# An LSTM step on one core: the forget gate summed first, the cell update as one scan

## What was changed

The forget gate of both halves gets a PSUM bank of its own (`f_ps`, two blocks deep), and its products come first in a step, so that it is complete after 19 of the 48 products. One sigmoid on ACT takes both halves, and one DVE product f*c (`kept`) follows. The gates i and g of half 0 are complete after 26 products, those of half 1 after 36. One tanh writes them into every fourth element of a buffer laid out in four slots per state, and one scan per half over that buffer (state = (in0 + state) * in1) leaves the new cell in the fourth slot. The output gate becomes a sigmoid, which ACT issues between the tanh of cell half 0 and that of half 1; the state becomes a plain product. The bank of the forget gate is cleared in four pieces per block by DVE. The linear layer, the transposed input and the transposed residual share one bank. The factors of two move: the weights of i are halved, and the others are left whole.

```diff
-        ifg_ps = [[pb(f"ifg_ps{q}{h}", [P, 4, BT, N]) for h in HALVES] for q in range(2)]
-        o_ps = [pb(f"o_ps{q}", [P, 2 * KC, BT, N]) for q in range(2)]
...
+        ig_ps = [[pb(f"ig_ps{q}{h}", [P, 4, BT, N]) for h in HALVES] for q in range(2)]
+        f_ps = pb("f_ps", [P, 2 * KC, BT, N])
+        o_ps = [pb(f"o_ps{q}", [P, 4, BT, N]) for q in range(2)]
+        side_ps = pb("side_ps", [P, 512])
...
+        def slot(scan, i):
+            return scan[..., i:SLOTS * N:SLOTS]
...
             def step(n, s):
                 t, q, r = n * BT + s, n % 2, s % 2
+                act.wait_ge(f_summed, t)
+                nc.scalar.activation(forget[r][:], f_ps[:, KC * q:KC * q + KC, s, :], ACT.Sigmoid,
+                                     scale=unscale_reg).then_inc(forget_ready, 1)
                 for h in HALVES:
-                    act.wait_ge(gates_ready[h], t)
-                    nc.scalar.activation(tg[r][h][:, 0:3, :], ifg_ps[q][h][:, 0:3, s, :], ACT.Tanh,
-                                         scale=unscale_reg).then_inc(tg_ready[h], 1)
+                    act.wait_ge(ig_summed[h], t)
+                    nc.scalar.activation(slot(scan_in[r][:, h], 2), ig_ps[q][h][:, 0:2, s, :], ACT.Tanh,
+                                         scale=unscale_reg).then_inc(ig_ready[h], 1)
+                act.wait_ge(c_ready[0], t + 1)
+                nc.scalar.activation(tc[r][0][:], slot(cells[1 - r][:, 0], 3), ACT.Tanh, scale=0.5).then_inc(tc_ready[0], 1)
                 act.wait_ge(o_summed, t)
-                nc.scalar.activation(to[r][:], o_ps[q][:, 0:KC, s, :], ACT.Tanh, scale=unscale_reg)
-                for h in HALVES:
-                    act.wait_ge(c_ready[h], t + 1)
-                    nc.scalar.activation(tc[r][h][:], tg[1 - r][h][:, 3, :], ACT.Tanh,
-                                         scale=0.5).then_inc(tc_ready[h], 1)
+                nc.scalar.activation(so[r][:], o_ps[q][:, 0:KC, s, :], ACT.Sigmoid, scale=unscale_reg).then_inc(so_ready, 1)
+                act.wait_ge(c_ready[1], t + 1)
+                nc.scalar.activation(tc[r][1][:], slot(cells[1 - r][:, 1], 3), ACT.Tanh, scale=0.5).then_inc(tc_ready[1], 1)
                 side(n, s)
...
+            def kept(t):
+
+                r = t % 2
+                dve.wait_ge(forget_ready, t + 1)
+                if t > 0:
+                    for h in HALVES:
+                        dve.wait_ge(c_ready[h], t)
+                nc.vector.tensor_tensor(slot(scan_in[r][:, :, 0], 3), forget[r][:], slot(cells[r][:], 3),
+                                        ALU.mult).then_inc(kept_ready, 1)
+
             def cell(t, h):
 
                 r = t % 2
-                dve.wait_ge(tg_ready[h], t + 1)
-                nc.vector.scalar_tensor_tensor(out=uv[r][h][:], in0=tg[r][h][:, 0:2, :], scalar=1.0,
-                                               in1=tg[r][h][:, 2:4, :], op0=ALU.add,
-                                               op1=ALU.mult).then_inc(uv_ready[h], 1)
-                dve.wait_ge(uv_ready[h], t + 1)
-                nc.vector.scalar_tensor_tensor(out=tg[1 - r][h][:, 3, :], in0=uv[r][h][:, 1, :], scalar=0.5,
-                                               in1=uv[r][h][:, 0, :], op0=ALU.mult,
-                                               op1=ALU.add).then_inc(c_ready[h], 1)
+                dve.wait_ge(ig_ready[h], t + 1)
+                dve.wait_ge(kept_ready, t + 1)
+                nc.vector.tensor_tensor_scan(cells[1 - r][:, h], scan_in[r][:, h, 0], scan_in[r][:, h, 1], 0.0,
+                                             ALU.add, ALU.mult).then_inc(c_ready[h], 1)
 
             def hidden_hi(t, h):
 
                 r, w = t % 2, (t + 1) % WIN
+                if h == 0:
+                    dve.wait_ge(so_ready, t + 1)
                 dve.wait_ge(tc_ready[h], t + 1)
-                nc.vector.scalar_tensor_tensor(out=H_hi[h][:, w, w, :], in0=to[r][:, h, :], scalar=1.0, in1=tc[r][h][:],
-                                               op0=ALU.add, op1=ALU.mult).then_inc(hi_made[h], 1)
+                nc.vector.tensor_tensor(H_hi[h][:, w, w, :], so[r][:, h, :], tc[r][h][:], ALU.mult).then_inc(hi_made[h], 1)
...
+            def zero_forget(n, piece):
+
+                w = KC * P // 4
+                dead = f_ps[:, KC * (n % 2):KC * (n % 2) + KC].rearrange("p k t s -> p (k t s)")
+                nc.vector.memset(dead[:, piece * w:(piece + 1) * w], 0.0).then_inc(f_zeroed, 1)
...
             def step(n, s):
                 t = n * BT + s
+                kept(t)
+                if 0 < n < NB - 1 and s < 4:
+                    zero_forget(n + 1, s)
                 for h in HALVES:
                     cell(t, h)
...
                 pe.wait_ge(hi_made[0], t)
-                hi_products(0, 0)
-
-                pe.wait_ge(tg_ready[1], t)
+                for h in HALVES:
+                    hi(F, h, 0)
+                    low_weight(F, h, 0)
+                for gate in (G, I):
+                    hi(gate, 0, 0)
+                for gate in (G, I):
+                    low_weight(gate, 0, 0)
+                pe.wait_ge(ig_ready[1], t)
                 if first:
-                    pe.wait_ge(rescaled[1], 1)
-                hi_products(0, 1)
+                    pe.wait_ge(ig_rescaled[1], 1)
+                for gate in (G, I):
+                    hi(gate, 1, 0)
                 if first:
                     pe.wait_ge(hi_ready[1], 1)
                     pe.wait_ge(lo_ready[1], 2)
                 pe.wait_ge(hi_made[1], t)
-                hi_products(1, 0)
+                for h in HALVES:
+                    hi(F, h, 1)
+                    low_weight(F, h, 1)
+                hi(G, 0, 1)
                 pe.wait_ge(lo_made[0], t)
-                products(0, 0, H_lo, wh_hi)
-                products(0, 1, H_lo, wh_hi, [0])
+                for h in HALVES:
+                    lo(F, h, 0)
                 pe.wait_ge(lo_made[1], t)
-                products(1, 0, H_lo, wh_hi).then_inc(gates_ready[0], 1)
-                products(0, 1, H_lo, wh_hi, [1, 2])
-                hi_products(1, 1)
-                products(1, 1, H_lo, wh_hi).then_inc(gates_ready[1], 1)
+                lo(F, 0, 1)
+                lo(F, 1, 1).then_inc(f_summed, 1)
+
+                hi(I, 0, 1)
+                for gate in (G, I):
+                    low_weight(gate, 0, 1)
+                for gate in (G, I):
+                    lo(gate, 0, 0)
+                lo(G, 0, 1)
+                lo(I, 0, 1).then_inc(ig_summed[0], 1)
```

More of the change, by code:

```diff
@@ L84, in lstm_modulated_residual @@
         ones = sb("ones", [1, P])
+        first_sigmoid = sb("first_sigmoid", [1, P])
         chunk_max = sb("chunk_max", [P, KC])
@@ L116, in lstm_modulated_residual @@
         o_sb = sb("o_sb", [P, 2, D])
-        tg = [[sb(f"tg{q}{h}", [P, 4, N]) for h in HALVES] for q in range(2)]
-        to = [sb(f"to{q}", [P, KC, N]) for q in range(2)]
-        uv = [[sb(f"uv{q}{h}", [P, 2, N]) for h in HALVES] for q in range(2)]
+        SLOTS = 4
+        scan_in = [sb(f"scan_in{q}", [P, KC, 2, SLOTS * N]) for q in range(2)]
+        cells = [sb(f"cells{q}", [P, KC, SLOTS * N]) for q in range(2)]
+        forget = [sb(f"forget{q}", [P, KC, N]) for q in range(2)]
+        so = [sb(f"so{q}", [P, KC, N]) for q in range(2)]
         tc = [[sb(f"tc{q}{h}", [P, N]) for h in HALVES] for q in range(2)]
@@ L126, in lstm_modulated_residual @@
         H_lo = [sb(f"H_lo{h}", [P, WIN, WIN, N], F16) for h in HALVES]
-        ifg_ps = [[pb(f"ifg_ps{q}{h}", [P, 4, BT, N]) for h in HALVES] for q in range(2)]
-        o_ps = [pb(f"o_ps{q}", [P, 2 * KC, BT, N]) for q in range(2)]
[L132 to L138, removed]
+        ig_ps = [[pb(f"ig_ps{q}{h}", [P, 4, BT, N]) for h in HALVES] for q in range(2)]
+        f_ps = pb("f_ps", [P, 2 * KC, BT, N])
+        o_ps = [pb(f"o_ps{q}", [P, 4, BT, N]) for q in range(2)]
+        side_ps = pb("side_ps", [P, 512])
+        y_ps = side_ps[:, 0:D]
+        xT_ps = side_ps[:, D:D + KC * P]
+        r_ps = side_ps[:, D:D + KC * P]
+        free_ps = ig_ps[1][1][:].rearrange("p a t s -> p (a t s)")
+        condT_ps = free_ps[:, 0:KC * N].rearrange("p (k s) -> p k s", k=KC)
+        max_row_ps = free_ps[0:1, P:2 * P]
+        max_all_ps = free_ps[:, 2 * P:2 * P + 1]
         x_loaded = [sem(f"x_loaded{q}") for q in range(2)]
@@ L166, in lstm_modulated_residual @@
         h0_ready = sem("h0_ready")
-        first_summed = [sem(f"first_summed{h}") for h in HALVES]
+        first_f_summed = sem("first_f_summed")
+        first_ig_summed = [sem(f"first_ig_summed{h}") for h in HALVES]
         first_o_summed = sem("first_o_summed")
-        rescaled = [sem(f"rescaled{h}") for h in HALVES]
+        f_rescaled = sem("f_rescaled")
+        ig_rescaled = [sem(f"ig_rescaled{h}") for h in HALVES]
         o_rescaled = sem("o_rescaled")
-        wx_doubled = [sem(f"wx_doubled{k}") for k in range(KC)]
+        wx_halved = [sem(f"wx_halved{k}") for k in range(KC)]
```

(216 more changed lines are left out.)

31 lines of the change are left out of this document (12 added, 19 removed).

## The computation

```python
def step(carry, xw_t):                 # xw_t: x @ Wx + b
    prev_h, prev_c = carry
    a = xw_t + prev_h @ Wh             # Wh: 256 x 1024
    i = jax.nn.sigmoid(a[:, :H])
    f = jax.nn.sigmoid(a[:, H:2 * H])
    o = jax.nn.sigmoid(a[:, 2 * H:3 * H])
    g = jnp.tanh(a[:, 3 * H:])
    next_c = f * prev_c + i * g
    next_h = o * jnp.tanh(next_c)
    return ((next_h, next_c), next_h)
...
    x = x + _L0_cond_ref(x, cond_1024, L0_cond_Wx, L0_cond_Wh, L0_cond_b)
    x = x + _L1_cond_ref(x, cond_1024, L1_cond_weight)
# _L1: d = rsqrt(sum((y*scale)^2 * weight^2) + EPS); out = ((Efou * y*scale) @ weight) * d
```

## Baseline

| what | value |
|---|---|
| time, median of 3 (lowest to highest) | 520.34 us (520.3 to 521.94) |
| the profiled execution: time | 519.28 us |
| the profiled execution: span | 517.5 us |
| PE busy | 470.6 us (91%), 13145 products |
| DVE busy | 369.0 us (71%), 2734 instructions |
| ACT busy | 241.1 us (47%), 1354 instructions |
| granted TensorE clock, mean | 0.998 |
| chain that ended last | PE 60%, DVE 27%, ACT 7%, issue 5% |

### Its profile

The page is one execution under the profiler, slowest core; times in us unless marked ns, Lnnn a source line. Parts: engine busy times, 40 slices in busy tenths (PEclk is TensorE's granted clock), DMA queues, the critical chain, the costliest instruction groups (busy, mean ns, idle before and its releaser), DMA issues.

```text
span 517.5 us, 30580 instructions
## 1 busy us (share of the span) xinstructions
PE 470.6 (91%) x13145; PEld 413.0 (80%) x13145; DVE 369.0 (71%) x2734; ACT 241.1 (47%) x1354; POOL 7.4 (1%) x19
## 2 busy tenths in 40 slices
PE   8889999989999899999989999899999989999885
PEld 6878878878788788878878788788878878788774
DVE  6687677776777777677776777777677776777775
ACT  3545454454444545454454544545454454544442
POOL 5000000000000000000000000000000000000000
PEclk9999999999999999999999999999999999999999
DMA  6000000000000000000000000000000000000000
GB/s 214 14 4 4 3 25 4 3 25 4 23 4 24 4 4 25 3 25 3 4 25 4 23 5 23 4 4 25 3 24 5 3 24 4 13 4 14 3 4 23
DMA packets 5656, 8.53 MB, mean 16 GB/s; under 512 B 624, under 2 KB 5008, under 8 KB 5520
## 3 DMA queue, kind: packets, MB, share of 16 engines
q1 hardware_dynamic: 5360, 6.44, 4.1%
q10 hardware_dynamic: 160, 0.14, 0.1%
HBM read 4.48 MB, written 2.10 MB: 13 GB/s over the span
## 4 chain that ended last, share of the span: by engine, by line
PE 60%; DVE 27%; ACT 7%; issue 5%; DVEq 0%
PE ifg_ps L722 44%; DVE tg L410 11%; DVE uv L406 9%; ACT tg L291 7%; DVE H_hi L418 6%; PE o_ps L722 5%; PE ifg_ps L642 4%; PE y_ps L658 2%; PE o_ps L642 2%; PE turn_ps L623 1%; PE o_ps L779 1%; PE turn_ps L662 1%; DVE chunk_max L365 0%; PE ifg_ps L652 0%; PE ifg_ps L772 0%
## 5 line engine op out<-in xcount | busy, mean ns | idle before, releaser
L722 PE MATMUL ifg_ps<-H_hi,wh_hi 128*128 128x32 f16 x3060 | 195.5, 177 | 41.2 <-DVE H_hi L418 38.3
L722 PEld LDWEIGHTS ifg_ps<-H_hi,wh_hi 128*128 128x128 f16 x3060 | 147.2, 96 | 94.4 <-DVE H_hi L418 93.5
L291 ACT ACTIVATE tg<-ifg_ps 128x24 f32<-128x24 f32 x510 | 97.4, 191 | 217.1 <-PE ifg_ps L722 195.6
L722 PE MATMUL ifg_ps<-H_hi,wh_lo 128*128 128x32 f16 x3060 | 191.9, 176 | 0.0
L406 DVE SCALAR_TENSOR_TENSOR uv<-tg 128x16 f32<-128x16 f32 x512 | 87.9, 172 | 113.2 <-ACT tg L291 112.3
L722 PE MATMUL ifg_ps<-H_lo,wh_hi 128*128 128x32 f16 x3060 | 153.5, 176 | 0.0
L722 PEld LDWEIGHTS ifg_ps<-H_hi,wh_lo 128*128 128x128 f16 x3060 | 148.5, 96 | 0.0
L722 PEld LDWEIGHTS ifg_ps<-H_lo,wh_hi 128*128 128x128 f16 x3060 | 112.7, 96 | 0.0
L297 ACT ACTIVATE tc<-tg 128x8 f32<-128x8 f32 x510 | 104.2, 204 | 16.3
L410 DVE SCALAR_TENSOR_TENSOR tg<-uv 128x8 f32<-128x8 f32 x512 | 85.3, 167 | 17.5
L418 DVE SCALAR_TENSOR_TENSOR H_hi<-to,tc 128x8 f16<-128x8 f32 x510 | 85.3, 167 | 8.8 <-ACT tc L332 0.8
(11 more groups left out here) (108 smaller groups left out, 261.2 us busy)
## 6 DMA issues: line engine op xcount, KB each, us to landing
out_dram<-o_sb SPq DMA_DIRECT2D x16, 128.0 KB, 2.3
x_in<-in_x_dram SPq DMA_DIRECT2D x15, 128.0 KB, 2.6
wh_sb<-in_L_cond_Wh_dram SPq DMA_DIRECT2D x2, 512.0 KB, 4.6
wx_sb<-in_L_cond_Wx_dram SPq DMA_DIRECT2D x2, 512.0 KB, 6.8
w_sb<-in_L_cond_weight_dram SPq DMA_DIRECT2D x1, 256.0 KB, 7.2
x_in<-in_x_dram ACTq DMA_DIRECT2D x1, 128.0 KB, 5.5
bias_rows<-in_L_cond_b_dram SPq DMA_DIRECT2D x3, 4.0 KB
cond_sb<-in_cond_dram ACTq DMA_DIRECT2D x1, 8.0 KB
```

Of the source, the lines that this page charges most:

```text
L291: nc.scalar.activation(tg[r][h][:, 0:3, :], ifg_ps[q][h][:, 0:3, s, :], ACT.Tanh, scale=unscale_reg).then_inc(tg_ready[h], 1)
L722: ins = nc.tensor.matmul(to[:, window, :], w[:, k, cols], part[k][:, s % WIN], start=False, stop=True, skip_group_check=True)
```

## On the chip

The kernel now needs 4.2% more time.

The changed kernel takes 542.5 us (median of 4, 542.24 to 542.81), against 520.55 us for the kernel before, timed beside it: ratio 1.042, 95% interval 1.04 to 1.0441. It is 22 us slower. The profiled execution has a span of 540.9 us, against 517.5 us.

What follows compares the result with a forecast made beforehand. The prediction took the chain through tanh, DVE and H_hi to bound ten steps of 16, PE the other six. About 0.11 us for 160 steps, 17 us, less about 1 for setup, gave 504 us, range 496 to 517.

Steps and rivals of the forecast that it cites:

- The forget product runs earlier, while PE still sums i and g: DVE, cell update: f*c runs early, and one scan replaces uv (0.19 us) and the new cell (0.17).
- the 0.16 us by which the new cell was to be ready sooner: Cell on DVE: a scan of 0.22 us replaces two operations and their gap; cell ready about 0.16 us sooner.
- One product more before the tanh, 0.03: PE, gates of half 0: complete after 26 products rather than 25, a cost of 0.03 us.
- The output sigmoid behind the cell's tanh, 0.07: ACT: output sigmoid issues behind the first tanh of the cell, so H_hi waits some 0.07 us longer.
- The credit of 0.05 for H_hi no longer queueing behind the second cell: DVE: H_hi no longer queues behind the second cell update, a gain of about 0.05 us.
- not 0.11: Sum of the terms in the ten steps of 16 that leave PE: about 0.11 us gained a step.
- Nothing in the six steps where the chain is PE throughout: Six steps of 16 (four y products, two turns): the change removes no PE work, so no gain is expected.
- not 160: Ten steps of 16, where the chain leaves PE: 160 steps were to gain, about 17 us in all.
- The way to a slower time that was named: PE stalls for the second H_lo, asked for after 17 products instead of 22, and the scan takes much longer; slower 0.15.
- 220 forecast: DVE: a scan over 32 elements estimated at 0.22 us, a little over the 16-element uv.
- The 536 us named for that case: Total if the PE stall and longer scan cost 0.1 us more in those 160 steps.

## Review

### Why the prediction was wrong

**The main cause.** The loss comes from two waits that end last and stand as instructions of their own. The scan has two waits, for the tanh of i and g and for f*c; the one for f*c, which ends last, is a separate entry of DVE's queue, and the scan starts 103 ns after f*c ends instead of 34. Merging the two into one wait, with the same work, brought 542.5 us down to 522.9. In 56 steps PE's wait for H_hi had become the separate one too, behind a wait for the clearing of the forget bank; swapping the two as well, together with moving the clearing behind the scans, brought 519.2 us, a ratio of 0.9984 to the kernel before. Putting a second, long-met wait before one DVE operation of the kernel before cost it 19 us without any added work (519.95 to 539.35 us). By the steps: 255 x 59 ns is 15.0 us, 56 x 68 ns is 3.8 us, and the span grew by 23.4; the other 4.5 us are single steps longer than their kind (5.9 us in all, against 1.4 before), whose cause is open.

The prediction counted operations and the gaps between them as the kernel before showed them, and there every operation on the chain had one wait. It put the second waits, which the diff shows, at nothing; no row of before had a price for one. The Trainium skill, "Perfetto Trace Analysis", section "Identifying Dependency Chains", says that an instruction waiting on several engines may have EventSemaphore instructions inserted before it; the trace agrees, with 512 such entries on the scan's second wait. "VectorE: DVE Perf Modes" in the Trainium skill, section "The DRAIN you can't avoid", reports that a semaphore after each operation cost nothing extra in its measurement; here that does not carry over to a second wait that ends last, which took 69 ns more.

**"The forget product runs earlier, while PE still sums i and g": this step failed.** The prediction took f*c for work off the path, so that the scan would follow the tanh of i and g at an ordinary gap. In the kernel after, f*c ends at 1316 ns after H_hi's start and the tanh of i and g at 1283, so f*c ends last by 33 ns, and the scan waits for it. Even with a single wait for both the scan starts 34 ns after f*c, at 1351, where 33 ns after the tanh would be 1316. So of the 0.16 us by which the new cell was to be ready sooner after the tanh begins, 0.11 came with one wait (599 ns before, 491 then), and 0.04 with two (560).

**The smaller terms.** One product more before the tanh, 0.03: right (827 to 860 ns from PE's first product to the tanh, 7 ns of it PE's wait for the second H_lo). The output sigmoid behind the cell's tanh, 0.07: right (it ends 72 ns after the tanh, and H_hi follows 32 ns later). The credit of 0.05 for H_hi no longer queueing behind the second cell: too large. Before, H_hi started 32 ns after the cell's tanh ended, an ordinary gap, and only 2 ns after the second cell ended: both held it alike. What had waited was the tanh itself, which started 57 ns after the cell instead of 33, and 81 ns after ACT started the tanh of o, so 24 ns were to be had. The tanh is also 17 ns longer on the strided cells. With the separate waits mended, the terms measure 32 (one product more) - 107 (the cell) - 24 (the tanh's start) + 17 (its length) + 71 (the sigmoid), in all -11 ns, as the steps do (1.940 to 1.929 us): without the separate waits the change was worth 0.01 us a step, not 0.11.

**"Nothing in the six steps where the chain is PE throughout": wrong.** They were 1.940 us like the others and became about 2.00, or 2.07 where they also have a clearing. PE's work filled them up to the arrival of H_hi, but did not set their length: with the waits mended they last 1.93 us too. Before the change PE's first product started 225 ns after H_hi in these steps as in the others, and both sorts lasted 1.940 us. That was the sign: the route over H_hi paced every step. So all 255 steps paid, not 160.

**The way to a slower time that was named is not what made it slower.** PE was to stall for the second H_lo and the scan to take much longer, 0.1 us more in 160 steps in all. PE does wait for the second H_lo, but its 19th product starts 471 ns after the first, against 464 before, and the scan took 225 ns against 220 forecast. The 536 us named for that case lie near the measured time by chance.

### What to carry to other kernels

Where steps are a chain of short operations, count the waits of each operation on it: a separate wait that ends last costs 69 ns on DVE here, 40% of a 170 ns operation, and one that is met early costs nothing that the trace shows (H_hi follows the sigmoid by 32 ns in spite of one). Write the wait that ends last first, so that the operation carries it, or let both producers raise one semaphore. And work that is moved "off the path" must be timed to its end against the route that it leaves: three routes here (forget gate, i and g, half 1) end within some 35 ns of each other, so shortening one alone brings little.

### What the runs showed of the hardware that was not expected

A separate wait has a price on PE also: 314 ns instead of 225 from H_hi's start to the first product, of which 68 ns reach the step. It was gone when the two waits changed places; the clearing moved in the same run, but its place had cost nothing on DVE.

Single pauses appear that the kernel before does not have after its first block. The chain of the kernel after shows one:

```profile
279.11 0.08 ACT so L310
279.19 0.37 issue
279.57 0.18 DVE H_hi L451
```

The tanh and the sigmoid that H_hi waits for were done, and DVE started 0.35 us later than usual. With the two waits merged, the clearing moved and PE's waits swapped, nine steps after the first block, all but one of them 32 or 33 steps from another, are 0.09 to 0.35 us longer. The number of such pauses goes with the entries in DVE's queue. After the first block, no step is more than 100 ns longer than its kind in the kernel before (2793 entries), 3 steps are in the kernel before with a wait added (3049), 8 in the mended one (3110) and 15 in the slow one (3622); the pages count 33, 35, 37 and 41 packets in one instruction queue. Whether the pauses come from fetching instructions was not tried.

The mean granted clock was 0.983 in the slow kernel, 0.998 before and 0.996 with the waits mended. In the slow kernel it fell to 0.50 (1.2 GHz) in five short stretches before the end, one of them from 279.8 us on, right behind the pause shown; the steps after it there were some 40 ns longer, a small part of the loss.
